# Weighted values regrouped among the steps of an attention pipeline, and the shifted maximum moved up on VectorE

**Trace summary.** The page is one execution under the profiler, slowest core; times in us unless marked ns, Lnnn a source line. Parts: engine busy times, 40 slices in busy tenths (PEclk is TensorE's granted clock), DMA queues, the critical chain, the costliest instruction groups (busy, mean ns, idle before and its releaser), DMA issues. The chain is left out here.

```text
span 2008.0 us, 43654 instructions
## 1 busy us (share of the span) xinstructions
PE 1937.3 (96%) x13682; PEld 1069.4 (53%) x13682; DVE 1411.2 (70%) x2467; ACT 1161.9 (58%) x2007; POOL 667.0 (33%) x726
## 2 busy tenths in 40 slices
PE   7999988999999999999999998999999999999999
PEld 5444435666666666666666665444444444444444
DVE  5765638898988989898988986755556464546542
ACT  4333328888888888889888885532323232323321
POOL 1010005666666666666666664000000000000000
PEclk9999999999999999999999999899999999999999
DMA  6786769888887888888877885634435253434110
GB/s 224 201 223 193 219 186 251 192 201 187 204 186 191 198 190 195 190 203 186 201 189 193 194 191 127 218 120 155 136 133 171 98 193 113 144 126 149 66 42 21
DMA packets 528972, 341.49 MB, mean 170 GB/s; under 512 B 415824, under 2 KB 465104, under 8 KB 528848
## 3 DMA queue, kind: packets, MB, share of 16 engines
q1 hardware_dynamic: 510016, 295.45, 57.7%
q0 software_dynamic: 18896, 45.19, 7.2%
HBM read 216.20 MB, written 42.47 MB: 129 GB/s over the span
## 5 line engine op out<-in xcount | busy, mean ns | idle before, releaser
L955 DVE CUSTOM_DVE_ANT_0 biased<-ps_attend,skew 128x1024 f32<-128x1024 f32 x512 | 624.2, 1220 | 101.3 <-PE ps_attend L1067 89.9
L1084 PE MATMUL ps_attend<-ident,probs 128*128 128x128 f32 x3072 | 430.0, 277 | 29.6 <-ACT probs_T L1019 27.6
L1006 ACT ACTIVATE probs<-biased,neg_max 128x1024 f32<-128x1024 f32 x384 | 442.7, 1157 | 14.6 <-DVE neg_max L955 13.2
L1084 PEld LDWEIGHTS ps_attend<-ident,probs 128*128 128x128 f32 x3072 | 351.3, 141 | 154.8 <-ACT probs_T L1019 83.0
L1294 ACT ACTIVATE hidden<-ps_feed,b1T 128x512 f32<-128x512 f32 x128 | 87.9, 687 | 497.7 <-PE ps_feed L1463 497.6
L1463 PE MATMUL ps_feed<-xT,w_cut 128*128 128x512 f16 x1536 | 351.7, 380 | 4.3 <-issue 2.7
L1473 PE MATMUL ps_feed<-w_cut,h_cut 128*128 128x512 f16 x1536 | 349.8, 379 | 0.0
L1067 PE MATMUL ps_attend<-k_parts,q_parts 128*128 128x512 f16 x1024 | 309.6, 384 | 7.4 <-PEq L87 4.4
L882 POOL TENSOR_TENSOR qk_cut<-probs,qk_cut 128x1024 f16<-128x1024 f32 x128 | 275.0, 2148 | 10.6
L1047 PE MATMUL ps_attend<-probs_T,v_head 128*32 128x256 f32 x3072 | 273.4, 385 | 0.0
L1391 DVE CAST h_cut<-hidden 128x512 f16<-128x512 f32 x128 | 54.4, 425 | 281.8 <-ACT hidden L1294 281.8
(11 more groups left out here) (95 smaller groups left out, 1871.5 us busy)
## 6 DMA issues: line engine op xcount, KB each, us to landing
weights_in<-in_w SPq DMA_DIRECT2D x128, 512.0 KB, 4.8
skew<-rel_scratch SPq DMA_DIRECT2D x64, 960.0 KB, 5.6
q_parts<-q_scratch SPq DMA_DIRECT2D x64, 256.0 KB, 3.1
k_parts<-k_scratch SPq DMA_DIRECT2D x128, 128.0 KB, 2.8
c_in<-in_ctx SPq DMA_DIRECT2D x8, 1024.0 KB, 5.9
x_in<-in_x POOLq DMA_DIRECT2D x8, 1024.0 KB, 6.7
k_scratch<-qk_cut SPq DMA_DIRECT2D x32, 256.0 KB, 2.5
v_scratch<-v_out SPq DMA_DIRECT2D x32, 256.0 KB, 2.5
```

The costliest lines, as they stand in the source:

```text
L955: dve.tensor_tensor_reduce(out=biased[:, t % 4], in0=ps[:, 2 * (t % 2):2 * (t % 2) + 2].rearrange("p b k -> p (b k)"), in1=skew[:, p, at:a ...
L1006: act.activation(probs[:, slot_of(unit)], biased[:, unit % 4], ACT.Exp, bias=bias, scale=-1.0, accum_out=row_sum[:, par, tile:tile + 1]).t ...
L1084: ins = pe.transpose(bank[:, k * P:(k + 1) * P], probs[:, slot_of((t - LAG) % QT), kt * P:(kt + 1) * P], ident[:])
```

**Timings so far.**

- median of 3 runs: 2011.42 us (2009.75 to 2013.76)
- profiled execution, its own time: 2009.57 us
- span of the profile: 2008.0 us, granted TensorE clock 0.994

**Reference program.**

```python
query  = (q @ w_q.T).reshape(batch, seq_len, H, D_K).transpose(0, 2, 1, 3)   # q = layernorm(x)
key_   = (k @ w_k.T).reshape(batch, seq_len, H, D_K).transpose(0, 2, 1, 3)   # k = v = ctx_1024
value  = (v @ w_v.T).reshape(batch, seq_len, H, D_K).transpose(0, 2, 1, 3)
scores = jnp.einsum('bhqd,bhkd->bhqk', query, key_) / jnp.sqrt(jnp.float32(D_K))
scores = scores + rel_bias.transpose(2, 0, 1)[None]
scores = jnp.where(mask, scores, -1000000000.0)
attn   = jax.nn.softmax(scores, axis=-1)
x      = jnp.einsum('bhqk,bhkd->bhqd', attn, value)
```

**Change tried.** The weighted values, in groups of 1, 3, 1 and 3 key tiles at the ends of steps 5, 7, 1 and 3, become groups of 2, 3 and 3 in steps 6, 0 and 4. Each group now stands directly behind the scores of its step, ahead of that step's transposes. Since the last group ends one step later, VectorE reads the sum in step 5 instead of step 4, and GpSimd cuts and stores it in step 7 instead of step 5. VectorE makes the shifted maximum directly behind the biased pass that gives the maximum, ahead of the copies of that step. `cut_probs` and the DMA transposes stay as they were.

```diff
--- before.py
+++ after.py
@@ -724,8 +724,8 @@
             k -= T_BANKS
 
 
-    VALUES_NEXT = {5: (0,), 7: (1, 2, 3)}
-    VALUES_AFTER = {1: (4,), 3: (5, 6, 7)}
+    VALUES_NEXT = {6: (0, 1)}
+    VALUES_AFTER = {0: (2, 3, 4), 4: (5, 6, 7)}
 
     with ExitStack() as ctx:
         sb = lambda name, shape, dt: ctx.enter_context(nc.sbuf_tensor(name, shape, dt))
@@ -913,7 +913,7 @@
                         repeat_reciprocals(n, p)
                     if t in (2, 6) and real(n):
                         cut_probs(n, t // 4)
-                    if t == 5 and real(n, 2) and real(n):
+                    if t == QT - 1 and real(n, 2) and real(n):
 
                         cut_and_store_head(pool, s, scratch, keep, n - 2, p)
                     if t == QT - 1 and real(n):
@@ -933,7 +933,7 @@
             def head(i, p):
                 n = i * 2 + p
                 for t in range(QT):
-                    if t == LAG + 1 and real(n, 2):
+                    if t == LAG + 2 and real(n, 2):
 
                         dve.wait_ge(values_ready, n - 1)
                         dve.wait_ge(read_act, count(n, spread_idx - PER, "act"))
@@ -956,6 +956,12 @@
                             out=biased[:, t % 4], in0=ps[:, 2 * (t % 2):2 * (t % 2) + 2].rearrange("p b k -> p (b k)"),
                             in1=skew[:, p, at:at + S][:, ::-1], scale=-1 / SCORE_SCALE, scalar=3e38, op0=ALU.add, op1=ALU.min,
                             accum_out=neg_max[:, col:col + 1]).then_inc(bias_done, 1)
+                    if t in BY_DMA and real(n):
+                        dve.wait_ge(bias_done, QT * n + t + 1)
+                        if real(n, 2):
+                            dve.wait_ge(probs_ready, QT * n + t - 2 * QT + 1)
+                        dve.tensor_scalar(neg_max_scaled[:, p, BY_DMA[t]:BY_DMA[t] + 1], neg_max[:, col:col + 1],
+                                          PROBS_LOG_SCALE, None, ALU.add).then_inc(scaled_max, 1)
                     if t == 1 and real(n, 1):
                         dve.wait_ge(probs_ready, QT * n)
                         dve.reciprocal(recip[:, 1 - p], row_sum[:, 1 - p]).then_inc(recip_done, 1)
@@ -971,12 +977,6 @@
                         dve.tensor_copy(probs_T[:, m_par, 4 * h:4 * h + 4, columns(unit)],
                                         ps[:, 4 + idx % T_BANKS].rearrange("p (k q) -> p k q", q=P)
                                         ).then_inc(read_dve, 1)
-                    if t in BY_DMA and real(n):
-                        dve.wait_ge(bias_done, QT * n + t + 1)
-                        if real(n, 2):
-                            dve.wait_ge(probs_ready, QT * n + t - 2 * QT + 1)
-                        dve.tensor_scalar(neg_max_scaled[:, p, BY_DMA[t]:BY_DMA[t] + 1], neg_max[:, col:col + 1],
-                                          PROBS_LOG_SCALE, None, ALU.add).then_inc(scaled_max, 1)
             loops(dve, head, True)
 
         @block.scalar
@@ -1070,6 +1070,12 @@
                                 ins = pe.matmul(bank, ident_b[:], penalty[:, slot, k * 512:(k + 1) * 512],
                                                 start=False, stop=True)
                         ins.then_inc(scores_ready, 1)
+                    if t in VALUES_NEXT and real(n, 1):
+                        for kt in VALUES_NEXT[t]:
+                            weighted_values(i if p == 1 else i - 1, 1 - p, n, kt)
+                    if t in VALUES_AFTER and real(n, 2):
+                        for kt in VALUES_AFTER[t]:
+                            weighted_values(i - 1, p, n, kt)
                     for idx in range(first_item[t], PER if t == QT - 1 else first_item[t + 1]):
                         kind, _, h = items[idx]
                         if not item_exists_at(n, idx):
@@ -1089,12 +1095,6 @@
                                 ins = pe.transpose(bank[:, u * P:(u + 1) * P],
                                                    recip_rows[:, u].rearrange("p c d -> p (c d)"), ident[:])
                         ins.then_inc(item_ready, 1)
-                    if t in VALUES_NEXT and real(n, 1):
-                        for kt in VALUES_NEXT[t]:
-                            weighted_values(i if p == 1 else i - 1, 1 - p, n, kt)
-                    if t in VALUES_AFTER and real(n, 2):
-                        for kt in VALUES_AFTER[t]:
-                            weighted_values(i - 1, p, n, kt)
 
             with pe.If(all_kept == 1):
                 loops(pe, lambda i, p: head(i, p, False), True)
```

**Effect.** Slower: a run takes 0.65% more time than it did.

The changed kernel takes 2024.77 us in the median of 4 runs (2023.0 to 2025.77), against 2012.59 us for the kernel before beside it: a ratio of 1.0065 (95% interval 1.0049 to 1.0081). It is slower by 12 us.

The account below looks back on a forecast made before the run. No engine was taken as full; waits between TensorE, VectorE and ScalarE set the pass. Halves of 7.0 and about 7.5 us gave 14.5 instead of 14.68; a mean 0.1 to 0.2 us a head, 64 times, about 8 us: 2003 us, between 1982 and 2021.

Parts of the forecast that it names:

- The sum over the three engines: Attention pass on TensorE, VectorE and ScalarE: 7.0 us plus about 7.5 us, so 14.5 instead of 14.68 us.
- the second half: Pass from step 4's scores on: a fifth key tile adds 0.5 us, lost wait returns 0.4 to 0.5; about 7.5 us.
- The forecast wait of TensorE for VectorE ahead of step 4's scores: End of the pass's first half: TensorE waits there for VectorE's chain of copies and biased passes; no separate size given.
- Each half: Pass split at step 4's scores: first half 7.0 us against 7.18, second about 7.5 us as before.
- no engine is full: Attention stage, 64 heads of eight steps: no engine is fully busy, and the change removes no work.
- The early maximum: Shifted maximum about 0.6 us earlier; ScalarE runs ahead, TensorE's transposes lose a few tenths of waiting in each half.
- The slow side: Step 0's late transposes cost VectorE 0.3 us more; a head 0.2 us longer, 2024 us; chance of slower 0.27.
- The rival: Step 0's late transposes lengthen VectorE's chain releasing step 4's scores by 0.3 us: 2024 us; chance of slower 0.27.

**Why the prediction was wrong.**

The forecast was 2003 us, 8 us faster; the time is 2024.8 us, 12 us slower.

**The main cause of the slower time: a wait that nobody moved.** The change puts GpSimd's cut and store of a finished head in step 7, and at the end of step 7 stands GpSimd's wait for that very store. It had been hidden, for the store was issued in step 5 and a cut of the probabilities of over 3 us came in between. Now GpSimd idles 4.3 us a pass there, its own loop takes about 15.0 us in the long passes, and through the late copy of the reciprocals it holds TensorE: 21.1 us in 36 stalls over the stretch from 500 to 1200 us, where before there was none. The price was measured in three ways. The changed kernel with the store put back in step 5 takes 1989.65 us, 35 us less. With the store left in step 7 and only the wait put ahead of the next write of its buffer it takes 1987.18 us, so the late place alone costs nothing without the wait directly behind it. And the kernel before with the late store alone takes 2024.32 us, as much as the whole change.

**The step that failed: GpSimd was left out of the sum.** The prediction followed TensorE, VectorE and ScalarE through a pass and took GpSimd, 33% busy over the span, for free. Its part of the diff, one step number, was read as following the later read of the sum, and its price was not asked. Over the stretch from 500 to 1200 us of the kernel before GpSimd was busy for 460 of 700 us, and the length of its loop in the new order can be added up from that trace: 3.6 us from the start of the reciprocals' copy to the end of the first cut of the probabilities (606.99 to 610.61), 3.3 for the second cut, 1.85 for the head's cut up to the issue of the store (610.61 to 612.46), 8.7 us in all. Behind that comes the store, with a median of 4.6 us to its landing, and, as the changed kernel shows, 0.3 to 0.6 us until the next copy starts. By this estimate, which no run has tried, the loop is 13.6 to 13.9 us, under the mean pass of 14.57 and just under the 14.18 us of the new order. So that trace shows how little room the new place leaves, and not yet a loss. The loss needs one thing more, which the prediction did not have either: in its new place the store lands after 5.8 us in the median instead of 4.6, and 8.65 + 5.8 + 0.3 to 0.6 is 14.8 to 15.1 us. With the wait moved the store is as slow (5.6 us), and the passes take 14.18 us.

How the loop's length reaches TensorE shows in the time from the start of the reciprocals' copy to the transposes that need it. Before, it is 5.5 us (606.99 to 612.48). A loop longer than the other engines' pass uses that up, pass by pass, and in a long pass of the changed kernel 0.54 us is left (422.38 to 422.92), with TensorE standing still.

**The sum over the three engines had the right sign and was too small.** It said that a pass would take 7.0 us from step 0's scores to step 4's and 7.5 us on to the next step 0, 14.5 in all. It took that for a gain of 0.1 to 0.2 us a head, but against before's mean pass of 14.57 us it is 0.07, or 4 us in all and not 8. With the store out of the way (put back in step 5) TensorE's timeline has

```profile
618.04 0.60 PE L1067 MATMUL ps_attend<-k_parts,q_parts 128*128 128x512 f16 x2 [0.66 <-DVE neg_max L955]
...
624.93 1.03 PE L1067 MATMUL ps_attend<-k_parts,q_parts 128*128 128x512 f16 x4
...
632.22 0.61 PE L1067 MATMUL ps_attend<-k_parts,q_parts 128*128 128x512 f16 x2 [0.65 <-DVE neg_max L955]
```

from step 4 (618.04) to step 4 (632.22). The middle row is steps 7 and 0 back to back; with step 0 about 0.43 us into it, the second half is 7.3 us and the first 6.9, together 14.18. The forecast wait of TensorE for VectorE ahead of step 4 is there (0.66 us). Each half was put 0.1 to 0.2 us too long, and 61 passes turn that into 20 us: regrouping and early maximum together are worth 21 us (2010.82 to 1989.65), not 8.

The prediction also said that no engine is full, and looked for the gain in waits. TensorE was busy for 678 of the 700 us from 500 to 1200 (with ends that are modelled), and its waits did not fall: 18.8 us in 48 passes before, 24.6 us in 50 with the regrouping alone. Its busy time fell, from 14.1 to 13.6 us a pass (678.37 and 672.13 us in 700 us of passes of 14.57 and 14.18). The matmuls are the same, but they follow each other otherwise. In step 5 the scores and transposes take 1.91 us up to the values behind them before (625.59 to 627.50), and 1.52 us up to the next scores with the regrouping alone (619.86 to 621.38):

```profile
625.59 0.59 PE L1067 MATMUL ps_attend<-k_parts,q_parts 128*128 128x512 f16 x2
...
626.99 0.44 PE L1089 MATMUL ps_attend<-ident,recip_rows 128*128 128x128 f32 x2
627.50 0.27 PE L1045 MATMUL ps_attend<-probs_cut_T,v_cut 128*32 128x256 f16 x1
```

```profile
619.86 0.59 PE L1067 MATMUL ps_attend<-k_parts,q_parts 128*128 128x512 f16 x2
...
621.16 0.38 PE L1095 MATMUL ps_attend<-ident,recip_rows 128*128 128x128 f32 x2
621.38 0.59 PE L1067 MATMUL ps_attend<-k_parts,q_parts 128*128 128x512 f16 x2
```

In step 1 it is 1.49 against 1.31 us, and the values in three groups take 3.9 us instead of 4.0 in four. That this is where the gain of the regrouping lies is read from the traces; no run took one of these joins at a time.

**The early maximum was credited with a gain that it does not have.** The prediction expected ScalarE to run ahead and TensorE's transposes to lose their stalls, 0.4 to 0.5 us in the second half. In the kernel before, the shifted maximum moved up alone gives 2010.52 against 2010.82 us, and with the regrouping 1989.65 against 1990.85 us. ScalarE waits less for the maximum (28.4 us instead of 63.7 in 48 passes), but TensorE's stall behind ScalarE moves from steps 2 and 6 to step 5 and is no smaller (26.5 us in total against 18.8). With the regrouping on top it is gone, but a wait of TensorE for VectorE ahead of step 4's scores stands in its place, 32.7 us in 50 passes.

**The slow side was priced right for the wrong reason.** The rival, late transposes of step 0 lengthening VectorE's chain, was given 2024 us, and 2024.8 us was measured. But with the same late transposes and the wait moved the kernel takes 1987 us, and with the late store and none of those transposes 2024.3 us. A number that fits does not confirm its mechanism.

How the 12 us come about: the regrouping takes away 20 us (1990.85 against 2010.41), the early maximum nothing that can be told from the spread, and the late store puts back 35 us (1989.65 to 2024.77). That leaves about 15 us; the medians before differ by 2 us between the comparisons. In the changed kernel GpSimd, and not one of the three busier engines, sets most passes: 46 of the 61 are over 14.3 us.

**What to carry to other kernels.**

Where work with a DMA moves in an engine's list, find every wait on that DMA's semaphore, also those that the diff does not touch, and ask what now lies between issue and wait. An engine that is busy a third of the time can still be the slowest loop: compare its length around one pass, waits for DMAs included, with the period, and leave room for a DMA that lands later in its new place. On when to wait, the Trainium skill has the general rule in "DMA: Bandwidth & Descriptors", section "Rules for kernel authors": issue early, compute, wait on the semaphore late. This case agrees: moving the wait alone was worth 38 us (2024.77 to 1987.18).

**What the runs showed of the hardware.**

The same 128 KB store takes longer to land in its new place: 4.6 us in the median before and 4.5 us with the store back in step 5, but 5.6 to 5.8 us in all three kernels that issue it in step 7. There it falls together with loads of a coming head: in one pass of the changed kernel the store is issued at 415.99 us and the sync engine issues the loads at 416.84 to 419.01. These get slower too (the 256 KB load of `q_parts` lands after 5.6 us instead of 3.1). That the two slow each other is argued from the times, and was not tried apart; how slow the store is in its new place is measured, and why stays open. The Trainium skill, in "DMA: Bandwidth & Descriptors", section "Anatomy of one DMA — SWDGE (gpsimd) path", gives a fit of 2.0 us and the bytes over 436 GB/s for a DMA issued by GpSimd. For this store an estimate by that page is 2.3 us; the runs show 4.5 to 5.8 us beside other transfers, and they decide.

The delay did not come as a steady one. Passes of the changed kernel went from 14.18 up to over 15 us, once to 16.0, and back, as GpSimd fell behind and caught up; the store took between 3.9 and 6.5 us to land. With the store back in step 5, or with the wait moved, all 61 passes are within 0.02 us of each other.
